# Columns by step in a graph network: one group of 128 steps per batch instead of two, tile rows loaded one stretch per batch, two sets of one-hots

## What was changed

Group q of the columns by step is made in batch 12 + q for the first 31 groups, and the last six go two to a batch (batches 43 to 45). The first 13 stretches of tile rows are still loaded four to a batch from batch 8; every later one is loaded alone, in batch q + 5, once the group that used its buffer is made, and each counts on one of two semaphores. The one-hots of the tiles and the intermediate `rho` exist twice, by the parity of the third. The tile numbers are loaded at batches 8, 13, 22, the one-hots made at 11, 19, 30, the keys finished at 26, 38, 47. Blocks are built from batch 49 instead of 48 in the first pass, nine fewer in all there. Some semaphores are no longer made where nothing uses them.

```diff
@@ -65,16 +65,18 @@
 NONE = 200.0
 GROUP = 5
 PASS_C = 216
-BUILD = {"mlp": (48, PASS_C, 9, 0), "gatv2": (0, PASS_C, 5, 1512), "gat": (0, PASS_C, 10, 2592)}
-NSP = 2592 + PASS_C * 10
+BUILD = {"mlp": (49, PASS_C, 9, 0), "gatv2": (0, PASS_C, 5, 1503), "gat": (0, PASS_C, 10, 2583)}
+NSP = 1 + 2583 + PASS_C * 10
 assert all(BUILD[a][3] + (BUILD[a][1] - BUILD[a][0]) * BUILD[a][2] == BUILD[b][3]
            for a, b in (("mlp", "gatv2"), ("gatv2", "gat"))) and NSP >= NS
 ROW_W = 4 * P
 THIRD = -(-SB // 3)
 THIRDS = [(0, THIRD), (THIRD, THIRD - 1), (2 * THIRD - 1, THIRD - 1)]
 assert THIRDS[-1][0] + THIRDS[-1][1] == SB
-LOAD_AT, HOT_AT, GROUPS_AT, KEYS_AT = (8, 22, 34), (11, 25, 37), (14, 27, 39), (22, 34, 46)
+TILES_AT, HOT_AT, KEYS_AT = (8, 13, 22), (11, 19, 30), (26, 38, 47)
+FIRST_GROUP, SINGLES = 12, 31
 LOADS = 4
+RING = 2
 
 
 class Layer:
...
@@ -257,8 +259,8 @@
             tile_lane = sb("tile_lane", [P, THIRD])
             tile_of = S["work"][:, :, :].rearrange("p k f -> p (k f)")[:, 0:THIRD * P].rearrange("p (b e) -> p b e", e=P)
             scratch = S["masks"][:, :, :, :].rearrange("p r a e -> p (r a e)").bitcast(BF16)
-            tile_hot, rho = (scratch[:, a * THIRD * P:(a + 1) * THIRD * P].rearrange("p (b e) -> p b e", e=P)
-                             for a in range(2))
+            tile_hots, rhos = ([scratch[:, a * THIRD * P:(a + 1) * THIRD * P].rearrange("p (b e) -> p b e", e=P)
+                                for a in pair] for pair in ((0, 1), (2, 3)))
 
         build_from, build_end, per_batch, first_step = BUILD[L.name]
         build_groups = [(k, min(GROUP, per_batch - k)) for k in range(0, per_batch, GROUP)]
...
@@ -329,13 +332,17 @@
             chain_s = sem("chain_s")
             step_loaded, step_scanned = sem("step_loaded"), sem("step_scanned")
             step_turned, step_found, step_stored = sem("step_turned"), sem("step_found"), sem("step_stored")
-            tiles_in, rows_in, tiles_hot = sem("tiles_in"), sem("rows_in"), sem("tiles_hot")
+            tiles_in, tiles_hot, first_rows_in = sem("tiles_in"), sem("tiles_hot"), sem("first_rows_in")
+            rows_in = [sem(f"rows_in{k}") for k in range(RING)]
             groups_made, cols_copied = sem("groups_made"), sem("cols_copied")
         lg_ready = (logits_ready if H > 1 else act_done) if soft else None
         block = ctx.enter_context(nc.Block())
 
         start = 56 if hist else GQ
 
+        def blocks_in(q):
+            return sum(1 for n in range(build_from, build_end) if n % 2 == q)
+
         def builds(b):
             return not isinstance(b.n, int) or build_from <= b.n < build_end
 
...
@@ -347,7 +354,10 @@
 
         def step_groups(n):
 
-            return [(h, k + g, g) for h, (k, m) in enumerate(THIRDS) for g in range(m) if g // 2 == n - GROUPS_AT[h]]
+            return [(h, k + g, g) for h, (k, m) in enumerate(THIRDS) for g in range(m) if n == group_at(k + g)]
+
+        def group_at(q):
+            return FIRST_GROUP + (q if q < SINGLES else SINGLES + (q - SINGLES) // 2)
 
         relD = S["rel_rows"]
         Tv = S["T_" + L.name].rearrange("(n p b) w -> n p (b w)", p=P, b=B)
...
@@ -411,23 +421,30 @@
             def load_steps(n):
 
                 for h, (k, m) in enumerate(THIRDS):
-                    if n == LOAD_AT[h]:
+                    if n == TILES_AT[h]:
                         sp.wait_ge(step_stored, 16)
                         if h:
                             sp.wait_ge(tiles_hot, h)
-                            sp.wait_ge(groups_made, k)
                         sp.dma_start(tile_of[:, 0:m, :].rearrange("p b e -> p (b e)"),
                                      S["step_of"][k * P:(k + m) * P].unsqueeze(0).to_broadcast([P, m * P])
                                      ).then_inc(tiles_in, 16)
-                    g = (n - LOAD_AT[h]) * LOADS
-                    w = min(LOADS, m - g)
-                    if g >= 0 and w > 0:
-                        _, firsts = nc.values_load_multi_w_load_instructions(
-                            first_tile[0:1, k + g:k + g + w], engines=[sp.engine], min_val=0, max_val=NTP - P,
-                            skip_runtime_bounds_check_because="the least of a tile's number and the last window's")
-                        for j, first in enumerate(firsts):
-                            sp.dma_start(step_rows[:, g + j, :], S["tile_rows"][bass.ds(first, P), :]
-                                         ).then_inc(rows_in, 16)
+                g = (n - TILES_AT[0]) * LOADS
+                if 0 <= g < THIRD:
+                    load_rows(range(g, min(g + LOADS, THIRD)))
+                q = n - 5
+                if THIRD <= q < SB:
+                    sp.wait_ge(groups_made, q - THIRD + 1)
+                    wait(sp, rows_in[q % RING], 16 * ((q - THIRD) // RING))
+                    load_rows([q])
+
+            def load_rows(numbers):
+                _, firsts = nc.values_load_multi_w_load_instructions(
+                    first_tile[0:1, numbers[0]:numbers[0] + len(numbers)], engines=[sp.engine], min_val=0,
+                    max_val=NTP - P,
+                    skip_runtime_bounds_check_because="the least of a tile's number and the last window's")
+                for q, first in zip(numbers, firsts):
+                    sp.dma_start(step_rows[:, q % THIRD, :], S["tile_rows"][bass.ds(first, P), :]
+                                 ).then_inc(first_rows_in if q < THIRD else rows_in[q % RING], 16)
 
             def later_writes(n):
 
...
@@ -668,9 +685,9 @@
                             dve.wait_ge(written, 16 * 2 * HEADS)
                         chain(v.tensor_scalar(tile_lane[:, 0:m], tile_of[:, 0:m, 0], float(NTP - P), None, ALU.min))
                         chain(v.tensor_tensor(tile_lane[:, 0:m], tile_lane[:, 0:m], S["lanes"][:, 0:m], ALU.add))
-                        v.tensor_tensor(tile_hot[:, 0:m, :], tile_of[:, 0:m, :], bc(tile_lane[:, 0:m], 2, [P, m, P]),
+                        v.tensor_tensor(tile_hots[h % 2][:, 0:m, :], tile_of[:, 0:m, :], bc(tile_lane[:, 0:m], 2, [P, m, P]),
                                         ALU.is_equal).then_inc(tiles_hot, 1)
-                    rho_h, mixed_h = rho[:, 0:m, :], tile_hot[:, 0:m, :]
+                    rho_h, mixed_h = rhos[h % 2][:, 0:m, :], tile_hots[h % 2][:, 0:m, :]
                     keys_h = S["keys"][:, k * P:(k + m) * P].rearrange("p (b e) -> p b e", e=P)
                     if n == KEYS_AT[h]:
                         dve.wait_ge(cols_copied, 3 * (k + m))
...
@@ -753,8 +770,8 @@
                 for h, q, g in step_groups(n):
                     act.wait_ge(groups_made, q + 1)
                     for to, a in ((S["src_lo"][:, q * P:(q + 1) * P], 0), (S["keys"][:, q * P:(q + 1) * P], 1),
-                                  (rho[:, g, :], 2)):
-                        if h and a == 2:
+                                  (rhos[h % 2][:, g, :], 2)):
+                        if h == 2 and a == 2:
                             act.wait_ge(tiles_hot, h + 1)
                         act.activation(to, build_ps[:, a * P:(a + 1) * P], ACT.Copy).then_inc(cols_copied, 1)
 
...
@@ -868,15 +885,17 @@
                     pe.matmul(build_ps[:, D:D + SB], step_last[:, :], ident[0:SB, 0:SB], start=True, stop=True
                               ).then_inc(step_turned, 1)
                 for h, q, g in step_groups(n):
-                    k, m = THIRDS[h]
-                    pe.wait_ge(rows_in, 16 * (k + m))
+                    if h:
+                        pe.wait_ge(rows_in[q % RING], 16 * ((q - THIRD) // RING + 1))
+                    else:
+                        pe.wait_ge(first_rows_in, 16 * THIRD)
                     pe.wait_ge(tiles_hot, h + 1)
                     wait(pe, cols_copied, 3 * q)
-                    hot_tiles = tile_hot[:, g, :]
-                    pe.matmul(build_ps[:, 0:P], step_rows[:, g, 0:P], hot_tiles, start=True, stop=True)
-                    pe.matmul(build_ps[:, P:2 * P], step_rows[:, g, P:2 * P], hot_tiles, start=True, stop=True)
-                    pe.matmul(build_ps[:, 2 * P:3 * P], step_rows[:, g, 2 * P:3 * P], hot_tiles, start=True, stop=False)
-                    pe.matmul(build_ps[:, 2 * P:3 * P], step_rows[:, g, 3 * P:4 * P], hot_tiles, start=False, stop=False)
+                    hot_tiles = tile_hots[h % 2][:, g, :]
+                    pe.matmul(build_ps[:, 0:P], step_rows[:, q % THIRD, 0:P], hot_tiles, start=True, stop=True)
+                    pe.matmul(build_ps[:, P:2 * P], step_rows[:, q % THIRD, P:2 * P], hot_tiles, start=True, stop=True)
+                    pe.matmul(build_ps[:, 2 * P:3 * P], step_rows[:, q % THIRD, 2 * P:3 * P], hot_tiles, start=True, stop=False)
+                    pe.matmul(build_ps[:, 2 * P:3 * P], step_rows[:, q % THIRD, 3 * P:4 * P], hot_tiles, start=False, stop=False)
                     pe.matmul(build_ps[:, 2 * P:3 * P], S["ones"][0:1, :], minus_lanes[:, :], start=False, stop=False)
```

(13 more changed lines are left out.)

## The program it belongs to

```python
def _L0_gnn_ref(node_feats, edge_feats, src, dst, W1, b1, W2, b2):
    x = jnp.concatenate([node_feats[src], node_feats[dst], edge_feats], axis=1)
    m = jnp.maximum(x @ W1 + b1, 0.0) @ W2 + b2
    return jax.ops.segment_sum(m, dst, num_segments=N_NODES)
...
def _L3_gnn_ref(xs, src, dst):
    gathered = xs[src]
    sums = jax.ops.segment_sum(gathered, dst, num_segments=N_NODES)
    counts = jax.ops.segment_sum(jnp.ones((src.shape[0],), dtype=xs.dtype), dst, num_segments=N_NODES)
    return sums / jnp.maximum(counts, 1.0)[:, None]
...
x = _layernorm(x + _L0_gnn_ref(x, edge_attr_32, src, dst, L0_gnn_W1, L0_gnn_b1, L0_gnn_W2, L0_gnn_b2), axis=-1)
x = _layernorm(x + _L1_gnn_ref(x, edge_index, edge_attr_16, ...), axis=-1)
x = _layernorm(x + _L2_gnn_ref(x, edge_index, L2_gnn_W, L2_gnn_a), axis=-1)
x = _layernorm(x + _L3_gnn_ref(x, src, dst), axis=-1)
```

## Where the time went without the edit

| | before |
|---|---|
| time, median of 3 | 7133.25 us (7124.9 to 7138.55) |
| profiled execution, its own time | 7136.89 us |
| its span | 7135.1 us |
| busy share PE / DVE / ACT / POOL | 77% / 67% / 20% / 69% |
| granted TensorE clock, mean | 0.567 |
| granted clock, 420 to 440 us | 0.50 |
| gathers started, 420 to 440 us | 12 |
| gathers started, 1000 to 1250 us | 201 |

### One profiled run, no edit

One profiled execution on the slowest core, in us unless ns is written; L12 is line 12 of the kernel. 1 busy time (PEld: TensorE's weight loads), 2 busy tenths in 40 slices (PEclk: granted clock), 3 DMA queues, 4 the chain that ended last, 5 costly groups with the idle time before them and its releaser, 6 DMA issues. The chain is left out here.

```text
span 7135.1 us, 134156 instructions
## 1 busy us (share of the span) xinstructions
PE 5497.3 (77%) x36891; PEld 4871.4 (68%) x36891; DVE 4787.3 (67%) x7961; ACT 1432.8 (20%) x4343; POOL 4955.4 (69%) x5209
## 2 busy tenths in 40 slices
PE   5678878777775787877777774588888888887299
PEld 4567766666664566666666653488888888887299
DVE  4446777777755777887878764566676667665455
ACT  1112222222212122222222221222222222221201
POOL 4776777777775777777777766377777777776434
PEclk6656666666665555555555555555555555555599
DMA  6656666666653655555555552555555555554397
GB/s 154 164 124 153 171 160 159 159 158 160 160 145 84 150 144 143 146 145 144 143 145 146 145 129 66 55 112 110 109 110 110 108 109 111 110 108 85 94 357 296
DMA packets 1384869, 995.18 MB, mean 139 GB/s; under 512 B 927344, under 2 KB 1293042, under 8 KB 1375059
## 3 DMA queue, kind: packets, MB, share of 16 engines
q1 hardware_dynamic: 906402, 750.00, 36.9%
q0 software_dynamic: 165856, 169.99, 15.0%
q10 hardware_dynamic: 312400, 72.71, 5.2%
HBM read 676.85 MB, written 315.92 MB: 139 GB/s over the span
## 5 line engine op out<-in xcount | busy, mean ns | idle before, releaser
L465 POOL DMA_INDIRECT gat_G<-gat_src,src_cols x1612 | 1527.2, 947 | 629.4 <-issue 480.5
L465 POOL DMA_INDIRECT mlp_G<-mlp_src,src_cols x1612 | 1536.3, 953 | 564.5 <-issue 485.1
L465 POOL DMA_INDIRECT gatv_G<-gatv_src,src_cols x1612 | 1527.7, 948 | 568.6 <-issue 459.1
L805 PE MATMUL gat_z<-gat_win,gat_hot 128*128 128x1 f32 x3234 | 721.0, 352 | 313.5 <-DVE gat_msg L549 221.3
L805 PEld LDWEIGHTS gat_z<-gat_win,gat_hot 128*128 128x128 f32 x3234 | 707.5, 330 | 356.8 <-issue 317.7
L801 PE MATMUL gatv_z<-attr_w,gatv_attrT 112*128 112x448 f32 x462 | 425.0, 1023 | 468.9 <-DVE gatv_msg L549 458.9
L841 PE MATMUL gat_sums<-gat_msg,gat_same 128*128 128x65 f32 x3234 | 713.8, 410 | 1.2 <-issue 1.2
L841 PEld LDWEIGHTS gat_sums<-gat_msg,gat_same 128*128 128x128 f32 x3234 | 708.3, 330 | 1.4 <-issue 1.4
L841 PE MATMUL gatv_sums<-gatv_msg,gatv_same 128*128 128x68 f32 x3234 | 681.6, 399 | 2.2 <-issue 2.2
L841 PEld LDWEIGHTS gatv_sums<-gatv_msg,gatv_same 128*128 128x128 f32 x3234 | 679.5, 318 | 2.5 <-issue 2.5
L841 PE MATMUL mlp_sums<-mlp_act_out,mlp_same 128*128 128x64 f32 x3234 | 614.5, 367 | 0.0
(11 more groups left out here) (494 smaller groups left out, 10649.4 us busy)
## 6 DMA issues: line engine op xcount, KB each, us to landing
mean_block<-blocks SPq DMA_DIRECT2D x74, 1568.0 KB, 10.2
sums_gatv<-gatv_out_rows SPq DMA_DIRECT2D x231, 252.0 KB
sums_gat<-gat_out_rows SPq DMA_DIRECT2D x231, 231.0 KB
blocks<-gat_build_area SPq DMA_DIRECT2D x216, 245.0 KB
mlp_rel<-rel_rows SPq DMA_DIRECT2D x231, 224.0 KB
sums_mlp<-mlp_out_rows SPq DMA_DIRECT2D x231, 224.0 KB
gatv_rel<-rel_rows SPq DMA_DIRECT2D x231, 224.0 KB
gat_rel<-rel_rows SPq DMA_DIRECT2D x231, 224.0 KB
```

What stands on the lines that cost most here:

```text
L465: pool.indirect_dma_start(out=G[:, b.gq, j * L.gathered:(j + 1) * L.gathered], out_offset=None, in_=L.gather_table, in_offset=bass.Indirec ...
L805: last = pe.matmul(z[b.q % 2][:, j * w:(j + 1) * w], hot[:, b.q, j, :], win[:, b.q, j, part * w:(part + 1) * w], start=not ax and part == ...
```

## Measured

Change in run time: +0.46%.

The changed kernel takes 7162.15 us (median of 9 runs, 7156.52 to 7185.88) against 7132.4 us (10 runs, 7124.9 to 7142.7): ratio 1.0046, 95% interval 1.0036 to 1.0056, so slower by 26 to 40 us. Its profiled execution took 7157.83 us, with a span of 7156.1 us, 21.0 us above the span of before. That is the difference that the two traces can explain. The medians differ by more, 29.75 us, because the profile of before was one of its slower executions and this one of the quicker ones of the changed kernel.

The account below looks back on a forecast made before the run. It took GpSimd's gathers, held to a six-batch lead over TensorE's z chain, as the bound. Batches 12 to 45 went from nearly 370 to 423 us, about 50 us more, giving 7183 us, range 7146 to 7205.

Parts of the forecast that it names:

- a chain through ScalarE's window loads bounds the grouped batches: First 50 batches, first edge pass: group copies, window loads, next z product follow in turn; 15.12 us with two groups.
- one group per batch takes about 2.55 us off the chain: Grouped batches of the first edge pass: the second group costs 2.55 us of 15.12, so one group leaves 12.57 us.
- the number of grouped batches, not the loads or the one-hots, sets the result: Batches 12 to 45: 34 grouped instead of 19 pay the chain's fixed part; row loads and one-hots hide or are negligible.
- the whole difference passes to the end: First edge pass: GpSimd's lead is used up in both kernels, so about 50 us reaches the end.
- the mean of the single-group batch: Batches 12 to 45 after the change: 31 single-group batches at about 12.2 us, slightly below 12.57 for some better clock.
- an allowance of 15 us for a higher clock: Batches 12 to 45 before the change: 385 us by sum, taken as nearer 370 for stretches at a higher clock.
- The strongest way to the other side: One-group stretch: TensorE gets full clock, halving 8.7 of 12.57 us; 31 us of waits vanish, about 7102 us; faster 0.10.

## Looking back

### Why the prediction was right in its direction and too high in its size

The main cause of the loss: 34 batches instead of 19 hold a group, and every batch that holds one pays the fixed part of a closed chain. ScalarE issues three of the seven window loads for the batch two ahead only after it has copied the groups out, and TensorE's next z product waits for those windows. GpSimd's gathers, which bound the pass, may be six batches ahead; the longer stretch of slow batches used the lead up, and GpSimd's waits for z grew from 35.0 to 60.3 us. The pass ended 20.6 us later in the trace, of 21.0 us that the whole span grew, and the medians grew by 29.75 us.

Point by point:

- **That a chain through ScalarE's window loads bounds the grouped batches** was right. With the window loads issued ahead of the copies, and nothing else changed, the changed kernel took 7106.86 us, 55 us less than without that edit (59 us when each is compared with the kernel before as timed beside it), and a batch of the stretch, 10.3 or 12.6 us in the changed kernel, took 8.85 us on average. The kernel before, with the same edit, took 7105.81 us: the two schedules differ by 1 us when the chain is cut and by 29.75 us when it is not.
- **That one group per batch takes about 2.55 us off the chain** was right: at a granted clock of 0.50 ten batches with one group took 12.59 us each, where the forecast had 15.12 - 2.55 = 12.57 us from the trace of before.
- **That the number of grouped batches, not the loads or the one-hots, sets the result** was right. With only the groups' batches put back, the kernel took 7130.49 us, ratio 0.9995 (0.9986 to 1.0004) to the kernel before.
- **That the whole difference passes to the end** was right: z of batch 47 came 21 us later than before (VectorE's operation on it starts at 612.05 us, not at 591.08), and the first pass ended 20.6 us later.
- **The term that failed in size is the mean of the single-group batch**, put at 12.2 us. From batch 13 to batch 44, z advanced from 223.92 to 568.74 us, 11.12 us a batch over 31 batches. That is 31 x 1.08 = 33 us less than forecast. The last three batches took 43.3 us and not 45.3. The side of before was sized well, with an allowance of 15 us for a higher clock that was a guess and came out: the forecast had nearly 370 us for the stretch, and the trace has 367.2 us from z of batch 13 to z of batch 47. After, it has 388.1 us and not 423. The excess was forecast at about 50 us and was 21 us in the traces and 30 us in the medians.
- **What made it smaller is TensorE's granted clock**, by one trace of each kernel; no run set the clock. The forecast had taken it from the two-group batches as almost always low. Of the one-group batches, 16 in a row (250.75 to 415.10 us by ScalarE's first copies) took 10.27 us each, and the next ten (to 541.03 us) 12.59 us each. The mean granted clock was 0.71 over those sixteen and 0.50 over those ten. Within a batch the z products ran alike in both, at 0.50, and in the quicker batches the clock rose behind them (0.93 in the one read); the sums took 1.98 us instead of 3.23, the counts 0.57 instead of 0.94, and from a group's first product to its first copy it was 1.07 us instead of 1.79. Those three give 2.34 us, and the period of these two batches differs by 2.21 us. The Trainium skill, "TensorE: Matmul & The Clock Gate", section "What's actually happening", has only two levels, 1.2 and 2.4 GHz; the trace agrees, with 0.50 over the slower batches, and the mean of 0.71 fits batches that run part of their work at either. Sixteen batches at 2.3 us less than 12.59 are 37 us, and the forecast's mean of 12.2 had allowed 31 x 0.37 = 11 us below 12.57 for this; so the clock is large enough to account for most of the 33 us.
- **The strongest way to the other side** named the same thing, full clock in the one-group stretch, but wanted it in the whole of each batch, so that the chain would fall below the 8.7 us pace of the gathers. The clock came in about half of the batches, and there only behind z. The idle time of TensorE ahead of z is not TensorE's work and was as long in the batch with the higher clock (3.89 us) as in the one without (3.75 us). Even a batch at the better clock took 10.3 us.

The wait for the windows can be read in a batch of the changed kernel: ScalarE starts to issue at 466.58 us, the three issues last 1.33 us, and z starts at 469.42 us, 1.5 us after the last issue ends. The Trainium skill, "DMA: Bandwidth & Descriptors", section "Anatomy of one DMA — SWDGE (gpsimd) path", gives a transfer on GpSimd's path a fixed cost of about 2 us, most of it the confirmation of the write. ScalarE's queue, in these rows, shows 2.84 us from the first issue to the use and 1.5 us from the last. It is a cost per batch and not per group, so spreading the groups over more batches pays it more often.

What stays open: why the clock rose behind z for 16 batches and then not for ten, with the same instructions in the batch, and whether it does so in every execution. The changed kernel's 9 runs spread over 29 us, against 18 us in the 10 runs of before, but 16 later runs of before spread over 31 us, so this says nothing of the change. The medians grew by 29.75 us and the two traces differ by 21.0 us; the rest lies in which executions were traced.

### What to carry to other kernels

Before work is spread thinner over more iterations, ask what one iteration pays for having any of it. Here an in-order engine did the copies first and the loads for a later batch second, so a batch with one group paid nearly all that a batch with two did. Look for a load issue that stands behind a wait it does not need: moving it ahead gained 30 us on the kernel before and 55 us on the changed one, where the choice between the two schedules of the groups is worth 30 us without it and 1 us with it. And where the engine that sets the pace may run ahead of the others (GpSimd by six batches here), slow batches cost nothing until that lead is gone; add up the excess over the whole stretch, not the cost of one batch.

### What the runs showed of the hardware that was not expected

- The same sequence of instructions settled into two periods, 10.27 us for 16 batches and 12.59 us for ten, by whether TensorE's clock rose after the z products or stayed at its lower level through the batch (mean granted clock 0.71 and 0.50), in one execution.
- A busier TensorE did not get more clock. Between 260 and 420 us the changed kernel kept it busy for 97.60 of 160 us at a mean granted clock of 0.71; with ScalarE's window loads issued ahead of its copies it was busy for 143.06 us at 0.59. In one batch there, 317.86 to 326.53 us, TensorE was busy for all of the 8.67 us, and the granted clock was 0.50 throughout. The window from 260 to 420 us of that run (busy us and instructions of PE, PEld, DVE, ACT and POOL, granted clock, DMA share, GB/s):

```profile
260.00:420.00 160.00, 143.06 (x1003) 122.38 (x1001) 81.65 (x100) 29.19 (x91) 122.48 (x124) 0.59 0.59 151
```
